# Scores and V's last quarter by 8 matmuls in place of 12, with a copy and an add of 256 columns ahead of the mask

## What was changed

`moving_hi` and `moving_lo` become two halves of one tile, so that one matmul can have x_hi as its weights and run over the high and the low parts of the same two blocks, 512 columns. `right(E)` is now four matmuls x_lo over `moving_hi` (256 columns) into the first half of a PSUM bank, and four x_hi over both (512 columns) into the whole bank. The second half then holds hi·lo apart. ScalarE copies it to SBUF (`side`), and VectorE adds it to the first half in PSUM, ahead of the mask. The 128 columns of `alpha` share the tile `side`.

```diff
-        moving_hi = sb("moving_hi", [P, CH, 12, P], F32R)
-        moving_lo = sb("moving_lo", [P, CH, 12, P], F32R)
+        moving = sb("moving", [P, 2, CH, 12, P], F32R)
+        moving_hi, moving_lo = moving[:, 0, :, :, :], moving[:, 1, :, :, :]
...
-        alpha = sb("alpha", [P, 2, P], F32)
+        side = sb("side", [P, 2, 2, P], F32)
+        alpha = side[:, :, 1, :]
...
+        V3 = V0 + LEFT
...
             def right(E):
                 slot, n, q, u = E // PACK % 3, 0, q_block(E), unit_of(E // PACK)
                 first = u > 0 and E == elements(u)[0]
-                for i in (0, 2, 3, 1) if first else range(CH):
+                order = (0, 2, 3, 1) if first else range(CH)
+                for i in order:
+                    if first:
+                        pe.wait_ge(c_hi_done, 8 * (u - 1) + {0: 4, 2: 4, 3: 6, 1: 8}[i])
+                    nc.tensor.matmul(vs_psum[:, E % 2, V3:V3 + 2 * P], x_lo[:, slot, i, E % PACK, :],
+                                     moving_hi[:, i, 3:q + 1:q - 3, :], start=(n == 0), stop=False, skip_group_check=True)
+                    n += 1
+                for i in order:
                     if first and i == 0:
                         pe.wait_ge(c_lo_done, 6 * (u - 1) + 4)
                     if first and i == 3:
                         pe.wait_ge(c_lo_done, 6 * u)
                     if first and i == 1:
                         pe.wait_ge(c_lo_late, 2 * u)
-                    for data, mov in ((x_hi, moving_hi), (x_hi, moving_lo), (x_lo, moving_hi)):
-                        mm = nc.tensor.matmul(vs_psum[:, E % 2, V0 + LEFT:S0 + P], data[:, slot, i, E % PACK, :],
-                                              mov[:, i, 3:q + 1:q - 3, :], start=(n == 0), stop=(n == 3 * CH - 1))
-                        n += 1
+                    mm = nc.tensor.matmul(vs_psum[:, E % 2, V3:V3 + 4 * P], x_hi[:, slot, i, E % PACK, :],
+                                          moving[:, 0:2, i, 3:q + 1:q - 3, :], start=False, stop=(n == 2 * CH - 1),
+                                          skip_group_check=True)
+                    n += 1
                 mm.then_inc(right_summed, 1)
...
+            def copy_sums(E):
+                act.wait_ge(right_summed, E + 1)
+                sums = vs_psum[:, E % 2, V3 + 2 * P:V3 + 4 * P].rearrange("p (k n) -> p k n", n=P)
+                nc.scalar.activation(side[:, E % 2, :, :], sums, ACT.Copy).then_inc(sums_copied, 1)
...
+                copy_sums(here[0])
                 split_v(here[0])
                 exponentials(here[0])
+                copy_sums(here[1])
                 split_probs(here[0])
                 for e, E in enumerate(here[1:], 1):
+                    if e > 1:
+                        copy_sums(E)
...
+            def add_sums(E):
+                dve.wait_ge(sums_copied, E + 1)
+                sums = vs_psum[:, E % 2, V3:V3 + 2 * P]
+                nc.vector.tensor_tensor(sums, sums, side[:, E % 2, :, :].rearrange("p k n -> p (k n)"),
+                                        ALU.add).then_inc(sums_added, 1)
...
             def mask_scores(E):
...
-                dve.wait_ge(right_summed, E + 1)
+                dve.wait_ge(sums_added, E + 1)
...
+                add_sums(here[0])
                 mask_scores(here[0])
                 find_max(here[0])
                 split_v(here[0])
                 invert_sum(here[0])
+                add_sums(here[1])
+                split_probs(here[0])
                 mask_scores(here[1])
                 find_max(here[1])
-                split_probs(here[0])
...
-                    mask_scores(E)
                     if e >= 4:
                         find_shift(here[e - 4])
+                    add_sums(E)
+                    mask_scores(E)
```

More of the change, by code:

```diff
@@ L196, in graph_attention_layernorm @@
         v_lo_done = sem("v_lo_done")
+        sums_copied = sem("sums_copied")
+        sums_added = sem("sums_added")
         alpha_done = sem("alpha_done")
@@ L1089, in _ @@
             residual(tail[1])
+            add_sums(last)
             mask_scores(last)
```

## What the kernel has to compute

```python
output = jnp.einsum('bni,io->bno', feature, weight)
q = jnp.einsum('bni,io->bno', feature, wq)
k = jnp.einsum('bni,io->bno', feature, wk)
alpha = jnp.einsum('bno,bmo->bnm', q, k)
alpha = jnp.maximum(alpha, 0.0) * (graph != 0).astype(alpha.dtype)
alpha = jax.nn.softmax(alpha, axis=1)
return jnp.einsum('bnm,bmo->bno', alpha, output)
...
x = _layernorm(x + _L0_gnn_ref(x, adj, L0_gnn_weight, L0_gnn_wq, L0_gnn_wk), axis=-1)
```

## Baseline

| what | before |
|---|---|
| median of the runs | 871.64 us |
| the profiled execution, its own time | 872.06 us |
| its span in the trace | 869.9 us |
| TensorE matmuls busy | 863.3 us, 99% |
| VectorE busy | 605.1 us, 70% |
| ScalarE busy | 495.8 us, 57% |
| GpSimd busy | 649.0 us, 75% |
| chain that ended last | TensorE 99% of the span |
| granted TensorE clock, mean | 0.998 of full speed |
| `right` (L488), share of the chain | 21% |
| `left` (L472), share of the chain | 30% |
| mean of a VectorE addition of 128x256 that reads PSUM (L883) | 416 ns |
| VectorE mask (L927): idle time ahead of it, all 128 | 84.9 us |

### Its profile

The page is one execution under the profiler, slowest core; times in us unless marked ns, Lnnn a source line. Parts: engine busy times, 40 slices in busy tenths (PEclk is TensorE's granted clock), DMA queues, the critical chain, the costliest instruction groups (busy, mean ns, idle before and its releaser), DMA issues.

```text
span 869.9 us, 13912 instructions
## 1 busy us (share of the span) xinstructions
PE 863.3 (99%) x4909; PEld 788.1 (91%) x4909; DVE 605.1 (70%) x1593; ACT 495.8 (57%) x948; POOL 649.0 (75%) x481
## 2 busy tenths in 40 slices
PE   9999999999999999999999999999999999999997
PEld 6989899898998989999898998989989899998997
DVE  5866757677676776767767676776767667677686
ACT  5755746556465554655647465564655546556453
POOL 4998877878778778787778778787787887877531
PEclk9999999999999999999999999999999999999999
DMA  8242625336152351624426253361524516244141
GB/s 317 74 154 74 216 75 164 104 106 210 49 183 84 124 192 50 214 92 124 152 83 208 75 170 98 107 208 49 188 80 128 187 59 207 100 127 140 37 146 49
DMA packets 47013, 113.10 MB, mean 130 GB/s; under 512 B 5216, under 2 KB 5472, under 8 KB 42720
## 3 DMA queue, kind: packets, MB, share of 16 engines
q1 hardware_dynamic: 46944, 112.22, 39.7%
HBM read 78.64 MB, written 33.55 MB: 129 GB/s over the span
## 4 chain that ended last, share of the span: by engine, by line
PE 99%; DVE 0%; issue 0%; POOLq 0%; POOL 0%; DVEq 0%
PE vs_psum L472 30%; PE vs_psum L488 21%; PE vs_psum L463 19%; PE q_psum L463 15%; PE out_psum L505 3%; PE out_psum L500 3%; PE out_psum L508 3%; PE vs_psum L398 1%; PE q_psum L385 0%; PE out_psum L385 0%; PE out_psum L503 0%; PE vs_psum L374 0%; PE q_psum L378 0%; PE out_psum L378 0%; DVE stats L968 0%
## 5 line engine op out<-in xcount | busy, mean ns | idle before, releaser
L741 POOL TENSOR_TENSOR x_lo<-xT_raw,x_hi 128x1024 fp32r<-128x1024 f32 x61 | 145.9, 2402 | 82.1 <-ACT x_hi L574 61.9
L772 POOL TENSOR_TENSOR t_lo<-t_sum,t_hi 128x1024 fp32r<-128x1024 f32 x62 | 148.1, 2400 | 37.9 <-ACT t_hi L582 37.9
L630 ACT ACTIVATE x_rows<-x_rows,shift,rstd 128x512 f32<-128x512 f32 x126 | 102.8, 817 | 126.1 <-DVE shift L982 126.0
L472 PE MATMUL vs_psum<-moving_hi,x_hi 128*128 128x384 f32 x512 | 171.7, 335 | 0.0
L472 PE MATMUL vs_psum<-moving_lo,x_hi 128*128 128x384 f32 x512 | 171.5, 335 | 0.0
L472 PE MATMUL vs_psum<-moving_hi,x_lo 128*128 128x384 f32 x512 | 171.4, 335 | 0.0
L778 POOL TENSOR_TENSOR moving_lo<-tmp,moving_hi 128x512 fp32r<-128x512 f32 (+1 forms) x96 | 119.1, 1263 | 40.1 <-ACT moving_hi L595 40.1
L488 PE MATMUL vs_psum<-moving_hi,x_lo 128*128 128x256 f32 x512 | 144.5, 282 | 0.0
L488 PE MATMUL vs_psum<-moving_lo,x_hi 128*128 128x256 f32 x512 | 144.3, 282 | 0.0
L488 PE MATMUL vs_psum<-moving_hi,x_hi 128*128 128x256 f32 x512 | 143.6, 281 | 0.0
L595 ACT ACTIVATE moving_hi<-tmp 128x512 fp32r<-128x512 f32 (+1 forms) x128 | 77.6, 609 | 75.3 <-DVE tmp L883 74.9
(11 more groups left out here) (138 smaller groups left out, 1993.0 us busy)
## 6 DMA issues: line engine op xcount, KB each, us to landing
xT_raw<-xT SPq DMA_DIRECT2D x32, 1024.0 KB, 5.5
x_rows<-rows SPq DMA_DIRECT2D x128, 256.0 KB, 3.7
y_rows<-x_rows SPq DMA_DIRECT2D x127, 256.0 KB, 2.9
adj<-adjT SPq DMA_DIRECT2D x32, 256.0 KB, 4.2
wqk_raw<-wqkT SPq DMA_DIRECT2D x4, 512.0 KB, 5.1
w_raw<-w SPq DMA_DIRECT2D x1, 1024.0 KB, 12.3
y_rows<-x_rows SPq DMA_DIRECT2D x2, 128.0 KB, 1.9
```

The lines of the kernel that those rows point to most:

```text
L472: mm = nc.tensor.matmul(vs_psum[:, E % 2, V0:V0 + LEFT], data[:, slot, i, E % PACK, :], mov[:, i, 0:3, :], start=(n == 0), stop=(n == 3 * ...
L630: nc.scalar.activation(x_rows[:, E % RING, :], x_rows[:, E % RING, :], ACT.Identity, bias=shift[:, c:c + 1], scale=rstd[:, c:c + 1]).then_ ...
L741: nc.gpsimd.tensor_tensor(x_lo[:, g % 3, 2 * part:2 * part + 2, :, :], xT_raw[:, 2 * part:2 * part + 2, :, :], f32(x_hi[:, g % 3, 2 * part ...
L772: nc.gpsimd.tensor_tensor(t_part(t_lo, u, g, 2 * part), t_sum[:, 2 * part:2 * part + 2, :, :], f32(t_part(t_hi, u, g, 2 * part)), ALU.subt ...
```

## A guess before measuring

The prediction took TensorE to bound the kernel: 871.6 us before, minus 4.3 us for fewer matmul starts, plus 0.7 us for stalls and the tail, gives 868.0 us, 8 times in 10 between 866.0 and 872.0.

## Timing with the edit

New time over old: 1.0035, so close to no change.

The changed kernel takes 874.61 us (median of 8 runs, 874.39 to 875.0); the kernel before took 871.81 us beside it (8 runs). The ratio is 1.0035, with a 95% interval of 1.0025 to 1.0044: 2.8 us slower, with an uncertainty of about 0.8 us.

The account below looks back on a forecast made before the run.

Parts of the forecast that it names:

- What bounds the kernel: Whole kernel: TensorE, 99% of the chain of waits; work added to other engines counts only where it makes TensorE wait.
- The gain in the scores' matmuls: In `right`, four matmuls' starts fewer per element with the same columns: 4.3 us less over 128 elements.
- The first estimate: `right` at 1.376 us, 0.044 us less than before; 128 of them give 5.6 us at most.
- The discount to 4.3 us: Gain in `right` cut from 5.6 us, as the attention's 512-column matmuls stand 0.23 us apart and more.
- what the change does to TensorE's own issue: On TensorE, any change to its issue counts in full, as no steady-state matmul waited; taken as 4.3 us less.
- Stalls and the tail: TensorE's waits in some units and at the kernel's end: 0.7 us added in all.
- the tightest place: A unit's first element: probabilities split 1.05 us before TensorE asked; afterwards expected 0.1 to 0.2 us ahead.
- the 0.9 us that the chain was to grow by: From last score to probabilities: a copy of 0.45 us on ScalarE and an add of 0.42 us on VectorE.
- The other outcome that the prediction named: ScalarE and VectorE lag past the slack; 15 full units stall 0.4 us or more each: 874 us; slower had chance 0.14.

## Afterwards

### Why the prediction was wrong

The prediction was 868.0 us (866.0 to 872.0), faster with a chance of 0.68; measured were 874.6 us, 2.8 us slower than before.

**The main cause.** The copy on ScalarE and the addition on VectorE stand in the chain from the scores to the probabilities, and this chain had no room for them at three kinds of places: in the first two units, at the first attention of each unit, and at the end. Put into the kernel of before with its twelve matmuls, they alone made it 4.8 us slower (876.46 against 871.66 us). The eight matmuls without them made it 1.8 us faster (869.83 us). The change is the sum of the two, to 0.2 us.

**What bounds the kernel: right.** TensorE is the bound, and work on other engines costs only where TensorE waits. 58 us more on VectorE and 41 us more on ScalarE made TensorE wait for under 5 us.

**The gain in the scores' matmuls: right in itself, 4.3 us forecast, 4.1 us measured** (182.4 to 178.3 us over all 128 elements). The first estimate was 5.6 us; it took 0.226 us for each of the four matmuls of 512 columns, which then took 0.92 us together (394.89 to 395.81), 0.230 us each. The discount to 4.3 us named this, but its size was not worked out from rows, so that it came so close is in part luck. And the sum took it as TensorE's whole gain. The step that failed here is "what the change does to TensorE's own issue": the matmuls that follow, the other three quarters of V, are unchanged and yet took 2.106 us in place of 2.087 us each, 2.2 us in all. With the copy and the addition left out they still did (392.64 to 394.75 us for one), so it is no contention with these. The kernel before showed the effect already: its first such group in a unit, behind the products of 512 columns, took 2.106 us. Only one stage had been measured, not a whole element.

**Stalls and the tail: the step that turned the sign.** The prediction allowed 0.7 us for all waiting; the traces show 4.5 us:

- 2.6 us in two waits in the first two units. The prediction called a unit's first element the tightest place and took its slack, 1.05 us, from one unit in the middle. The first units have another order of work on ScalarE: in the trace of before, the first probabilities of the second unit were ready only 0.58 us ahead of their matmul (70.73 and 71.31 us), less than the 0.9 us that the chain was to grow by. In the changed kernel the copy came behind four splits of 1 us each in one case, and behind a split that waits for GpSimd in the other. Putting just these two copies earlier brought the kernel from 874.6 to 872.2 us; about 0.5 us of the two waits stayed. The mask of before ran on VectorE under these splits; the new copy made the scores depend on an engine that had other work ahead of it. The Trainium skill ("TensorE: Matmul & The Clock Gate", the table of specifications) has ScalarE as a strict FIFO; the trace agrees, with the copy at 70.07 us behind a split at 69.10 us that had waited 1.70 us, while the scores lay ready.
- 1.0 us at the first attention of the units. The prediction expected the probabilities 0.1 to 0.2 us ahead of TensorE, with a short stall in some units. From the third unit on they were 0.15 us ahead of their matmul's start (split until 389.31, matmul at 389.46 us), and yet TensorE lost about 0.06 us in every unit: its next matmul came 0.30 us later, in place of 0.23 us. What failed is the instant from which the slack was counted. The probabilities are the weights of that matmul, and the rows of their weight load (PEld) show that they are needed earlier: the load began 0.17 us ahead of the matmul before (440.32 and 440.49 us), and in the changed kernel 0.11 us behind the split and only 0.04 us ahead of the matmul (389.42 and 389.46 us). The first row is of before, the others are of the changed kernel:

```profile
440.32 0.19 PEld L500 LDWEIGHTS out_psum<-v_hi,probs_hi 128*128 128x128 f32 x1
...
388.39 0.37 ACT L633 ACTIVATE side<-vs_psum 128x256 f32<-128x256 f32 x1
388.94 0.37 ACT L644 ACTIVATE probs_hi<-q_psum,inv_sum 128x128 fp32r<-128x128 f32 x1 [0.18 <-DVE inv_sum L970]
...
389.42 0.19 PEld L515 LDWEIGHTS out_psum<-v_hi,probs_hi 128*128 128x128 f32 x1
389.46 0.46 PE L515 MATMUL out_psum<-v_hi,probs_hi 128*128 128x512 f32 x1
389.76 0.39 PE L518 MATMUL out_psum<-v_lo,probs_hi 128*128 128x512 f32 x1
```

- 0.9 us at the end. The last element has nothing to hide behind: VectorE gets to the last split of V at 865.86 us, 1.9 us behind the end of TensorE's last V group; before it was 1.0 us (863.53 against 862.50 us).

```profile
865.29 0.22 PE L545 MATMUL out_psum<-v_lo,probs_hi 128*128 128x128 f32 x1
866.47 0.45 PE L548 MATMUL out_psum<-v_lo,probs_hi 128*128 128x384 f32 x1 [0.95 <-DVE v_lo L987]
```

**The other outcome that the prediction named**, a stall of 0.4 us or more in each of 15 full units because the lag of ScalarE and VectorE builds up, gave nearly the measured time, 874 us, but for a reason that did not occur. From the third unit to the last but one only the first attention of each unit waited, and ScalarE and VectorE kept TensorE's pace of 4.2 us per element: VectorE still had 0.5 us of idle time ahead of an addition on average (68.6 us ahead of 128).

Account: -4.1 (scores' matmuls) + 2.2 (V's matmuls) + 2.6 + 1.0 + 0.9 (waits) + 0.2 (products) - 0.5 (the opening, whose matmuls are the same in both kernels; no cause was found) = +2.3 us in the two traces. Without the opening it is 2.8 us, the difference of the medians. The 0.2 us in the products came with the eight matmuls as well as with the copy and the addition, each alone; why is open.

### What to carry to other kernels

Fewer, larger matmuls that need side work afterwards are paid for on the chain from their result to the next user, and that chain has to be followed once for every different order of the work: first units, middle and tail, not the middle alone. The room that a matmul's weights have is counted to the start of their load, not of the matmul. A step that ran on one in-order engine and is now made on two waits for whatever stands ahead of it on both. And a gain in TensorE's issue is measured over a whole period of the loop, since unchanged matmuls behind the changed ones may take back part of it: here 2.2 of 4.1 us.

### What the runs showed of the hardware

In an even row of matmuls with a weight load each, all fp32r, the starts stood 0.120, 0.173 and 0.227 us apart at 256, 384 and 512 columns (in the kernel before, in this order: the second of two `right` in a row, 1.440 us for twelve; the later matmuls of `left`; the products). That is the column count at 2.4 GHz (0.107, 0.160, 0.213 us; the granted clock was 1.00 there) and 0.013 us more for each, whatever its size. What the 0.013 us are was not shown.

By these distances an element (`right`, `left` and an attention) would have gone from 4.200 to 4.147 us; it went from 4.207 to 4.193 us. So a row of mixed sizes runs with more than its even distances, 0.007 us an element before and 0.046 us after. A group of 384 columns behind matmuls of 512 began 0.171, 0.175, 0.178, 0.185, 0.176, 0.181 us apart and then went even; the twelve matmuls of the group took 2.106 us. With four matmuls of 256 columns in between they took nearly the same (2.108 us, in a kernel that issued the four of 512 first), with twelve in between 2.087 us (the kernel before). It is not a price of each change of size: with the four small and the four large matmuls of `right` in turn, ten changes of size an element in place of four, an element took 4.187 us in place of 4.193 us. Nor is it set by the size just ahead. What makes it stayed open.

A matmul can be held up by its weights although they are ready before it starts. The probabilities were ready 0.15 us ahead of the start of the matmul that has them as weights, and the matmul behind it still came 0.07 us late; their load had begun 0.17 us ahead of the matmul where nothing waited, and 0.04 us ahead of it here.
